# Adapter loads issued by GpSimd from its own DMA queue, between its diagonals, instead of by SyncE

## The chip, the cores and the metric

One core of one Trainium2 chip. The metric is the device time of one execution in microseconds (us). The core has TensorE (PE in the profile: matmuls; PEld: its weight loads), VectorE (DVE), ScalarE (ACT), GpSimd (POOL) and SyncE (SP, which only issues DMAs here). Engines run their own instruction streams and meet at semaphores: wait_ge(s, n) holds an engine until s has reached n. A DMA adds 16 to its semaphore when it has landed.

## The reference

For each of 8 samples b (256 rows, 1024 columns, float32):

```python
out1 = x @ W.T + b + (x @ sign) * coeff[b]    # sign = 2 * mask[b] - 1, W 1024x1024
x = x + out1
x = x + x @ weight[ids[b]].T                  # one of 8 adapters, 1024x1024
```

The masks are 8 x 1024 x 1024 int32, the adapters 8 x 1024 x 1024 float32; ids has one adapter number for each sample, known only on the device.

## The kernel before, in words

The first layer is h = x (I + W.T + coeff * sign), so for each sample a matrix M of 1024 x 1024 is made. Its rows come in 8 chunks k of 128 rows; chunk n of all 64 is a mask tile (`masks`, a ring of 4 slots; in the opening also two slots of `natural`). ScalarE turns it into signs (`sign`), VectorE adds the transposed W (`add_sum`, L654), and as float32 is kept as the sum of two float32r parts, ScalarE rounds it (`round_M`, L506) and VectorE takes the rest (`rest_M`, L662), which raises M_done. TensorE multiplies it with x in `first(n)` (24 matmuls, L387); `rest(k)` is the second half of the chunks of sample 1.

The second layer is out = h (I + w), w the transposed adapter of the sample. It comes in 8 units for each sample, 64 units g in all; each is 128 rows of the adapter, 512 KB, in four DMAs of 128 KB, each with 128 row pieces of 1 KB. Units go through `natural`, a ring of 4 slots (RING = 4). A unit's way: `load_unit(g)` issues its DMAs; `add_diagonal(g)` on GpSimd (L320) waits for them (natural_loaded) and adds ones to the diagonal; `turn_w(g)` on VectorE (L669) transposes 32 x 32 blocks in place; `round_w(g)` on ScalarE (L521) and `rest_w(g)` on VectorE (L673) write the two parts and raise w_done. The slot is free then, for unit g + 4. TensorE uses them in `second(b, t)` (L418, 24 matmuls each): t = 0 and 1 want the first four units of the sample, t = 2 and 3 the other four. `round_h` and `rest_h` (L685) stand between the two layers.

The order on each engine is written out by hand. The opening takes samples 0 and 1 together, 16 chunks in an order of its own (OPENING), with the first 11 units between them; from chunk 16 on (OPEN) a loop makes one chunk and one unit in each iteration. VectorE's order around the change is: add_sum(12), turn_w(0), add_sum(13), add_sum(14), add_sum(15), rest_M(12), turn_w(1), rest_w(0), turn_w(2), rest_M(13), rest_w(1), rest_w(2), turn_w(3), rest_M(14), rest_M(15), turn_w(4), rest_w(3), rest_h(0), turn_w(5), rest_w(4), rest_w(5), rest_h(1), turn_w(6), turn_w(7), rest_w(6), rest_w(7), turn_w(8), add_sum(16), turn_w(9), rest_x(2, 0), rest_w(8), rest_M(16), turn_w(10), rest_w(9), rest_w(10), add_sum(17), rest_x(2, 1), turn_w(11), rest_M(17). At the end it is turn_w(60), rest_w(59), ..., turn_w(63), rest_w(63).

SyncE issues all large DMAs in program order: x, W, masks, units and results. Each load waits for its slot: a mask for M_done, a unit for w_done of four units before (L224 reads the id from SBUF into a register, L227 issues). GpSimd makes the identity `ident`, adds it to the diagonal blocks of W (L330) and then does the 64 diagonals.

Of the kernel before, what the change touches and what calls it, by code (L numbers as in the profile page):

```python
# [5 lines left out]
P = 128  # L6
SQ = 32
GRP = P // SQ
# [7 lines left out]
DMA = 16  # L16
RING = 4
# [12 lines left out]
def build(nc, x, coeff, ids, mask, W, bias, weight, out):  # L30
    B, S, D = x.shape
    K = D // P
    ST = S // P
    Q = D // GRP
    HALF = D // 2
    CHUNKS = B * K
# [12 lines left out]
    with ExitStack() as ctx:  # L49
        def sb(name, shape, dt):  # L50
            return ctx.enter_context(nc.sbuf_tensor(name, shape, dt))

        def sem(name):
            return ctx.enter_context(nc.semaphore(name))
# [5 lines left out]
        ids_row = sb("ids_row", [1, B], I32)  # L60

        natural = sb("natural", [P, RING, D], F32)
# [23 lines left out]
        ids_loaded = sem("ids_loaded")  # L86
# [3 lines left out]
        natural_loaded = [sem(f"natural_loaded{i}") for i in range(RING)]  # L90
# [10 lines left out]
        M_done = sem("M_done")  # L101
# [3 lines left out]
        w_done = sem("w_done")  # L105
        x_turned = sem("x_turned")
# [10 lines left out]
        def chunk_of(n):  # L117
            return OPENING[n] if n < OPEN else (n // K, n % K)
# [5 lines left out]
        def mask_place(n):  # L124

            if n >= OPEN:
                return masks[:, n % RING, :], mask_loaded[n % RING], n // RING
            r = n % OPEN_RING
            tile = masks[:, r, :] if r < RING else natural[:, r - 2, :].bitcast(I32)
            return tile, mask_loaded[r], n // OPEN_RING + 1  # L130
# [30 lines left out]
        def unit_landed(g):  # L161
            return DMA * GRP * (g // RING + 1)


        def x_arrives(b):
            return natural[:, :ST, :] if b == 1 else x_nat[:, :, :]
# [8 lines left out]
        def half_count(b, half):  # L175
            return 2 * half + b if b < 2 else 2 * b + half
# [15 lines left out]
        @block.sync  # L192
        def _(sp):
            def load_W(k):
                sp.dma_start(W_nat[:, k, :].rearrange("p (t i) -> p t i", i=P),
                             W[:, k * P:(k + 1) * P].rearrange("(t p) i -> p t i", p=P)).then_inc(W_loaded[k], DMA)

            def load_mask(n):
                b, k = chunk_of(n)
                tile, loaded, _ = mask_place(n)  # L200
                if n >= OPEN:
                    sp.wait_ge(M_done, n - RING + 1)
                elif n >= OPEN_RING:
                    sp.wait_ge(M_done, n - OPEN_RING + 1)
                sp.dma_start(tile, mask[b, k * P:(k + 1) * P, :]).then_inc(loaded, DMA)

            def load_x(b, half):
                if b >= 2:

                    sp.wait_ge(x_turned, half_count(b - 1, half) + 1 if b > 2 else 3)  # L210
                at = slice(half * HALF, (half + 1) * HALF)
                sp.dma_start(x_arrives(b)[:, :, at], x[b, :, at].rearrange("(s p) i -> p s i", p=P)
                             ).then_inc(x_staged[half] if b == 1 else x_loaded[half], DMA)

            def load_unit(g):
                if g == 0:
                    sp.wait_ge(ids_loaded, DMA)
                    sp.wait_ge(x_turned, 4)
                if g in (2, 3):

                    sp.wait_ge(M_done, 9 + g)
                if g >= RING:
                    sp.wait_ge(w_done, g - RING + 1)
                who = sp.value_load(ids_row[0:1, g // K:g // K + 1], min_val=0, max_val=weight.shape[0] - 1)  # L224
                m = g % K
                for a in range(GRP):
                    sp.dma_start(natural[a * SQ:(a + 1) * SQ, g % RING, :].rearrange("r (c f) -> r c f", f=Q),  # L227
                                 weight[bass.ds(who, 1), m * P:(m + 1) * P, a * Q:(a + 1) * Q]
                                 .rearrange("a (c r) f -> r (a c) f", r=SQ)).then_inc(natural_loaded[g % RING], DMA)

            def store(b, t):
                q, s = t // ST, t % ST
                sp.wait_ge(out_taken, 4 * b + t + 1)
                sp.dma_start(out[b, s * P:(s + 1) * P, q * HALF:(q + 1) * HALF], out_sb[:, t % 2, :]
                             ).then_inc(stored[t % 2], DMA)

            load_x(0, 0)
            load_W(0)
            load_mask(0)
            load_W(1)  # L240
            load_mask(1)
            load_mask(2)
            load_mask(3)
            load_W(2)
            load_x(1, 0)
            load_mask(4)
            load_mask(5)
            load_W(3)
            load_W(4)
            load_mask(6)  # L250
            load_mask(7)
            load_x(0, 1)
            load_W(5)
            load_x(1, 1)
            load_mask(8)
            load_mask(9)
            load_mask(10)
            load_W(6)
            load_W(7)
            load_mask(11)  # L260
            load_mask(12)
            load_unit(0)
            load_mask(13)
            load_mask(14)
            load_mask(15)
            load_unit(1)
            load_unit(2)
            load_unit(3)
            load_unit(4)
            load_mask(OPEN)  # L270
            load_unit(5)
            load_mask(OPEN + 1)
            load_unit(6)
            load_x(2, 0)
            load_unit(7)
            load_x(2, 1)
            load_unit(8)
            load_unit(9)
            load_unit(10)
            store(0, 0)  # L280
            load_unit(11)
            load_mask(OPEN + 2)
            store(0, 1)
            load_unit(12)
            load_unit(13)
            store(0, 2)
            store(0, 3)
            load_mask(OPEN + 3)

            for n in range(OPEN, CHUNKS + 2):  # L290
                b, i = n // K, n % K
                if n + RING < CHUNKS:
                    load_mask(n + RING)
                if n - 2 < CHUNKS:
                    load_unit(n - 2)
                if i == 2 and b + 1 < B:
                    for half in range(2):
                        load_x(b + 1, half)
                if i - 1 in T_OUT and b <= B:
                    store(b - 1, T_OUT[i - 1])  # L300
                if i == 0 and 3 <= b:
                    store(b - 2, 2)
                if i == 1 and 3 <= b:
                    store(b - 2, 3)
            for t in range(4):
                store(B - 1, t)
            for t in range(2):
                sp.wait_ge(stored[t], DMA * 2 * B)

        @block.gpsimd  # L310
        def _(pool):
            def add_diagonal(g):
                m = g % K
                at = slice(m // 2 * SQ, (m // 2 + 1) * SQ)
                row = natural[at, g % RING, m % 2 * P:m % 2 * P + SQ]
                one = ident[at, at]
                diag = bass.AP(row.tensor, row.offset, [row.ap[0], (Q + SQ, GRP), (1, SQ)])
                ones = bass.AP(one.tensor, one.offset, [one.ap[0], (0, GRP), (1, SQ)])
                pool.wait_ge(natural_loaded[g % RING], unit_landed(g))
                nc.gpsimd.tensor_tensor(diag, diag, ones, ALU.add).then_inc(w_diag_added, 1)  # L320

            nc.gpsimd.memset(ident[:, :], 0.0).then_inc(ident_steps, 1)
            pool.wait_ge(ident_steps, 1)
            nc.gpsimd.affine_select(out=ident[:, :], in_=ident[:, :], compare_op=ALU.not_equal, fill=1.0, base=0,
                                    pattern=[[-1, P]], channel_multiplier=1).then_inc(ident_steps, 1)
            pool.wait_ge(ident_steps, 2)
            for k in range(K):
                pool.wait_ge(W_loaded[k], DMA)
                diag = W_nat[:, k, k * P:(k + 1) * P]
                nc.gpsimd.tensor_tensor(diag, diag, ident[:, :], ALU.add).then_inc(W_diag_added, 1)  # L330
            pool.wait_ge(W_diag_added, K)
            for g in range(CHUNKS):
                if g:
                    pool.wait_ge(w_diag_added, g)
                add_diagonal(g)

        @block.tensor
        def _(pe):
# [468 lines left out]
```

## Time and profile before

| what | us |
|---|---|
| median of 3 runs | 404.85 (403.4 to 412.76) |
| the profiled execution | 403.49 |
| its span in the profile | 401.4 |
| TensorE busy | 392.9 (98%) |
| VectorE busy | 352.3 (88%) |
| ScalarE busy | 256.2 (64%) |
| GpSimd busy | 53.7 (13%) |
| DMA: bytes, mean rate | 88.56 MB, 221 GB/s |

The span runs from the first to the last instruction of the profiled execution; its own time is 2.1 us longer. Busy is time in which an engine executes; waiting, and issuing DMAs, are not busy. An engine's idle time is put down to what released it. Matmuls overlap in the records, so their durations are not to be added up: TensorE's pace is read from starts. In the chain, each piece is what the next one had to wait for.

### The profile page before, as it was taken

The page shows a single profiled execution, that of the slowest core. Times are in us where ns is not written, and L with a number is a line of the kernel's source. Part 1 is how long each engine was busy: PE and PEld are TensorE (multiplying, and loading weights), DVE is VectorE, ACT ScalarE, POOL GpSimd, SP SyncE. Part 2 cuts the span into 40 slices and gives each one's busy share as a digit, 9 for nine tenths or more (in the row PEclk, how much of TensorE's full clock was granted, in tenths as well). Part 3 has the DMA queues.
Part 4 walks back from the last instruction along what each step waited for, and adds up shares of the span by engine and source line. Part 5 has one row for each costly group of instructions (what it writes and reads, how often), then busy time and mean ns, then how long its engine had stood idle before and what let it go on. Part 6 is the DMA issues. An engine that isn't in the chain of part 4 may idle for free.

```text
span 401.4 us, 7261 instructions
## 1 busy us (share of the span) xinstructions
PE 392.9 (98%) x2578; PEld 359.8 (90%) x2578; DVE 352.3 (88%) x344; ACT 256.2 (64%) x321; POOL 53.7 (13%) x78
## 2 busy tenths in 40 slices
PE   7898999999999999999999999999999999999996
PEld 7898999888999999999999999999999999999885
DVE  0699899999999899989998999988998999988830
ACT  2799876766665766678566586656675685664521
POOL 1021110010021202110111111001000112111000
PEclk9999999999999999999999999999999999999999
DMA  8999877979999999999989996999579999745411
GB/s 224 374 314 315 300 153 195 236 186 249 260 251 251 232 234 232 255 215 225 206 258 223 233 225 219 257 251 250 146 214 243 221 220 210 223 132 149 140 52 52
DMA packets 64629, 88.56 MB, mean 221 GB/s; under 512 B 7250, under 2 KB 48210, under 8 KB 64594
## 3 DMA queue, kind: packets, MB, share of 16 engines
q1 hardware_dynamic: 63360, 88.10, 88.4%
q8 instruction: 20, 0.33, 0.4%
q10 hardware_dynamic: 1234, 0.01, 0.2%
q14 instruction: 15, 0.12, 0.1%
HBM read 79.70 MB, written 8.39 MB: 219 GB/s over the span
## 4 chain that ended last, share of the span: by engine, by line
PE 85%; DVE 9%; ACT 3%; DMA 2%; issue 1%; SPq 0%; DVEq 0%
PE second_ps L418 38%; PE first_ps L387 37%; PE first_ps L418 6%; PE turn_ps L370 3%; DVE masks L654 2%; DMA masks<-in_mask_Bx4096x_ik_dram 2%; ACT masks L491 1%; ACT WT L486 1%; DVE natural L669 1%; DVE M_lo L662 1%; DVE w_lo_left L673 1%; DVE h_lo L662 1%; DVE h_lo L685 1%; DVE w_lo_right L662 1%; PE turn_ps L350 1%
## 5 line engine op out<-in xcount | busy, mean ns | idle before, releaser
L387 PE MATMUL first_ps<-x_lo,M_hi 128*128 128x256 f32 x416 | 118.4, 285 | 0.0
L387 PE MATMUL first_ps<-x_hi,M_lo 128*128 128x256 f32 x416 | 117.7, 283 | 0.0
L387 PE MATMUL first_ps<-x_hi,M_hi 128*128 128x256 f32 x416 | 117.7, 283 | 0.0
L506 ACT CAST M_hi<-masks 128x1024 fp32r<-128x1024 f32 (+1 forms) x57 | 57.6, 1011 | 79.7 <-DVE masks L654 42.1
L654 DVE SCALAR_TENSOR_TENSOR masks<-masks,coeffs,WT 128x1024 f32<-128x1024 f32 x60 | 77.0, 1290 | 13.5 <-ACT WT L486 13.5
L320 POOL TENSOR_TENSOR natural<-natural,ident 32x128 f32<-32x128 f32 x64 | 46.7, 730 | 289.2 <-DMA natural<-in_L_cond_weight_dram 289.2
L387 PEld LDWEIGHTS first_ps<-x_lo,M_hi 128*128 128x128 f32 x416 | 79.7, 192 | 1.1 <-ACT out_sb L544 0.2
L387 PEld LDWEIGHTS first_ps<-x_hi,M_hi 128*128 128x128 f32 x416 | 79.7, 192 | 0.9
L387 PEld LDWEIGHTS first_ps<-x_hi,M_lo 128*128 128x128 f32 x416 | 79.7, 192 | 0.0
L669 DVE STREAM_TRANSPOSE natural<-natural 128x1024 f32<-128x1024 f32 x64 | 78.7, 1232 | 0.7 <-POOL natural L320 0.7
L662 DVE TENSOR_TENSOR M_lo<-masks,M_hi 128x1024 fp32r<-128x1024 f32 (+1 forms) x57 | 66.5, 1166 | 10.9 <-ACT M_hi L506 10.9
L491 ACT ACTIVATE masks<-masks 128x1024 f32<-128x1024 int32 x60 | 62.8, 1055 | 3.5 <-DMA masks<-in_mask_Bx4096x_ik_dram 3.5
L521 ACT CAST w_hi_left<-natural 128x1024 fp32r<-128x1024 f32 x32 | 33.6, 1050 | 18.1 <-DVE natural L669 17.6
L418 PE MATMUL second_ps<-w_hi_right,h_lo 128*128 128x512 f32 x112 | 44.1, 394 | 0.0
L418 PE MATMUL second_ps<-w_hi_right,h_hi 128*128 128x512 f32 x112 | 43.7, 391 | 0.0
L418 PE MATMUL second_ps<-w_hi_left,h_lo 128*128 128x512 f32 x112 | 43.7, 390 | 0.0
L418 PE MATMUL second_ps<-w_hi_left,h_hi 128*128 128x512 f32 x112 | 43.7, 390 | 0.0
L418 PE MATMUL second_ps<-w_lo_right,h_hi 128*128 128x512 f32 x112 | 43.7, 390 | 0.0
L418 PE MATMUL second_ps<-w_lo_left,h_hi 128*128 128x512 f32 x112 | 43.6, 389 | 0.0
L673 DVE TENSOR_TENSOR w_lo_right<-natural,w_hi_right 128x1024 fp32r<-128x1024 f32 x32 | 42.0, 1316 | 0.7 <-ACT w_hi_right L521 0.7
L673 DVE TENSOR_TENSOR w_lo_left<-natural,w_hi_left 128x1024 fp32r<-128x1024 f32 x32 | 41.3, 1292 | 0.3 <-ACT w_hi_left L521 0.2
L521 ACT CAST w_hi_right<-natural 128x1024 fp32r<-128x1024 f32 x32 | 33.6, 1054 | 8.9 <-DVE natural L669 6.5
(77 smaller groups left out, 542.9 us busy)
## 6 DMA issues: line engine op xcount, KB each, us to landing
natural<-in_L_cond_weight_dram SPq DMA_DIRECT2D x256, 128.0 KB, 5.6
masks<-in_mask_Bx4096x_ik_dram SPq DMA_DIRECT2D x60, 512.0 KB, 9.1
out_dram<-out_sb SPq DMA_DIRECT2D x32, 256.0 KB, 4.7
x_nat<-in_x_dram SPq DMA_DIRECT2D x14, 512.0 KB, 7.5
W_nat<-in_L_cond_W_dram SPq DMA_DIRECT2D x8, 512.0 KB, 8.1
natural<-in_mask_Bx4096x_ik_dram SPq DMA_DIRECT2D x4, 512.0 KB, 8.9
natural<-in_x_dram SPq DMA_DIRECT2D x2, 512.0 KB, 9.6
bias_col<-in_L_cond_b_dram ACTq DMA_DIRECT2D x4, 1.0 KB, 6.8
```

The source lines that it names most:

```text
L320: nc.gpsimd.tensor_tensor(diag, diag, ones, ALU.add).then_inc(w_diag_added, 1)
L350: done = nc.tensor.transpose(turned_W[:, t * P:(t + 1) * P], W_nat[:, k, t * P:(t + 1) * P], ident[:, :])
L370: done = nc.tensor.transpose(turned_x[:, k, s * P:(s + 1) * P], x_arrives(b)[:, s, at:at + P], ident[:, :])
L387: done = nc.tensor.matmul(acc(b, u), left, right, start=(k == 0 and u % 2 == 0 and j == 0), stop=(k == K - 1 and u % 2 == 1 and j == 2))
L418: done = nc.tensor.matmul(out_ps(b, t), left, right, start=(u == 0 and j == 0), stop=(u == K - 1 and j == 2))
L491: nc.scalar.activation(tile.bitcast(F32), tile, ACT.Copy, scale=2.0, bias=-1.0).then_inc(sign_done, 1)
L506: done = nc.scalar.copy(part.rearrange("p u (a j) -> p a u j", j=SQ), whole[:, :, u0:u0 + part.shape[1], :])
L521: nc.scalar.copy(w_part(w_hi, g), turned_unit(g)).then_inc(w_hi_done, 1)
L654: nc.vector.scalar_tensor_tensor(out=tile, in0=tile, scalar=coeffs[:, b:b + 1], in1=WT[:, k, :], op0=ALU.mult, op1=ALU.add).then_inc(sum_d ...
L662: done = nc.vector.tensor_tensor(part.rearrange("p u (a j) -> p a u j", j=SQ), whole[:, :, u0:u0 + part.shape[1], :], rounded.rearrange("p ...
L669: nc.vector.transpose(natural[:, g % RING, :], natural[:, g % RING, :]).then_inc(w_turned, 1)
L673: nc.vector.tensor_tensor(w_part(w_lo, g), turned_unit(g), w_part(w_hi, g).bitcast(F32), ALU.subtract).then_inc(w_done, 1)
```

## The change

load_unit moves, with its waits, from SyncE's program to GpSimd's. The DMAs are the same in number, size and address. Two waits of unit 0 (ids_loaded, x_turned 4) stand ahead of the loop. GpSimd issues units 0 to 3, then does diagonals 0 and 1, and from there a load and a diagonal alternate: load g + 3 stands behind diagonal g. On SyncE nothing stands in the place of the 64 calls; the rest keeps its order. The programs of TensorE, ScalarE and VectorE are the same.

```diff
@@ sync: load_unit is taken out, and its 64 calls; two of the places
             load_mask(11)
             load_mask(12)
-            load_unit(0)
             load_mask(13)
             load_mask(14)
             load_mask(15)
-            load_unit(1)
...
                 if n + RING < CHUNKS:
                     load_mask(n + RING)
-                if n - 2 < CHUNKS:
-                    load_unit(n - 2)
@@ gpsimd
+            def load_unit(g):
+                if g in (2, 3):
+
+                    pool.wait_ge(M_done, 9 + g)
+                if g >= RING:
+                    pool.wait_ge(w_done, g - RING + 1)
+                who = pool.value_load(ids_row[0:1, g // K:g // K + 1], min_val=0, max_val=weight.shape[0] - 1)
+                m = g % K
+                for a in range(GRP):
+                    nc.gpsimd.dma_start(natural[a * SQ:(a + 1) * SQ, g % RING, :].rearrange("r (c f) -> r c f", f=Q),
+                                        weight[bass.ds(who, 1), m * P:(m + 1) * P, a * Q:(a + 1) * Q]
+                                        .rearrange("a (c r) f -> r (a c) f", r=SQ)
+                                        ).then_inc(natural_loaded[g % RING], DMA)
...
             pool.wait_ge(W_diag_added, K)
+            pool.wait_ge(ids_loaded, DMA)
+
+            pool.wait_ge(x_turned, 4)
+            for g in range(RING):
+                load_unit(g)
             for g in range(CHUNKS):
                 if g:
                     pool.wait_ge(w_diag_added, g)
                 add_diagonal(g)
+                if g >= 1 and g + 3 < CHUNKS:
+                    load_unit(g + 3)
```

GpSimd before, from the last diagonal block of W to the diagonals of units 0 to 4 (L330 adds to W_nat, L320 to a unit in `natural`):

```order
L330 TENSOR_TENSOR W_nat<-W_nat,ident 128x128 [waits W_loaded7]
L320 TENSOR_TENSOR natural<-natural,ident 32x4x32 [waits natural_loaded0,W_diag_added]
L320 TENSOR_TENSOR natural<-natural,ident 32x4x32 [waits natural_loaded1,w_diag_added]
L320 TENSOR_TENSOR natural<-natural,ident 32x4x32 [waits natural_loaded2,w_diag_added]
L320 TENSOR_TENSOR natural<-natural,ident 32x4x32 [waits natural_loaded3,w_diag_added]
L320 TENSOR_TENSOR natural<-natural,ident 32x4x32 [waits natural_loaded0,w_diag_added]
```

Each diagonal waits only for its own unit and for the diagonal before it. GpSimd now, from diagonal 1 on (L288 is the diagonal, L296 reads the id, L299 issues; the DMAs are those of unit 4):

```order
L288 TENSOR_TENSOR natural<-natural,ident 32x4x32 [waits natural_loaded1,w_diag_added]
L296 TENSOR_LOAD ids_row [waits w_done]
L296 ISA x2
L299 ISA
L299 DMA natural<-in_L_cond_weight_dram 32x4x256
L299 ISA
L299 DMA natural<-in_L_cond_weight_dram 32x4x256
L299 ISA
L299 DMA natural<-in_L_cond_weight_dram 32x4x256
L299 ISA
L299 DMA natural<-in_L_cond_weight_dram 32x4x256
L288 TENSOR_TENSOR natural<-natural,ident 32x4x32 [waits natural_loaded2,w_diag_added]
```

Ahead of diagonals 0 and 1 stand four loads of the same kind as this one, and diagonal 2 stands behind the wait for w_done and behind the four DMAs of unit 4. So it goes on up to unit 63.

SyncE before, around the load of unit 0 (L205 is a mask, L224 and L227 the unit):

```order
L205 DMA masks<-in_mask_Bx4096x_ik_dram 128x1024 [waits M_done]
L224 TENSOR_LOAD ids_row [waits x_turned,ids_loaded]
L224 ISA x2
L227 ISA
L227 DMA natural<-in_L_cond_weight_dram 32x4x256
L227 ISA
L227 DMA natural<-in_L_cond_weight_dram 32x4x256
L227 ISA
L227 DMA natural<-in_L_cond_weight_dram 32x4x256
```

SyncE now, in the same place:

```order
L195 DMA W_nat<-in_L_cond_W_dram 128x8x128 x2
L205 DMA natural<-in_mask_Bx4096x_ik_dram 128x1024 [waits M_done]
L205 DMA masks<-in_mask_Bx4096x_ik_dram 128x1024 [waits M_done] x6
L212 DMA x_nat<-in_x_dram 128x2x512 [waits x_turned] x2
L218 DMA out_dram<-out_sb 128x512 [waits out_taken]
L205 DMA masks<-in_mask_Bx4096x_ik_dram 128x1024 [waits M_done]
```

The masks follow one another, and the wait for x_turned and the issues of the units are gone from between them.

## Rows read from the trace of the kernel before

**Rows 1.** The page: busy time of TensorE; 40 slices of 10 us, granted clock.
```profile
PE 392.9 (98%) x2578; PEld 359.8 (90%) x2578; DVE 352.3 (88%) x344; ACT 256.2 (64%) x321; POOL 53.7 (13%) x78
...
PEclk9999999999999999999999999999999999999999
```

**Rows 2.** Stretches: busy time of each engine (instructions), granted clock, DMA share, GB/s.
```profile
104.00:371.00 267.00, 267.00 (x1738) 244.83 (x1738) 252.12 (x237) 174.28 (x212) 38.23 (x48) 1.00 0.95 222
```

**Rows 3.** The chain that ended last, in order of time: start us, us, what.
```profile
70.96 3.15 DVE h_lo L685 x8
...
74.15 11.19 PE first_ps L418 x48
...
98.04 6.06 PE first_ps L387 x48
...
167.44 2.87 PE first_ps L387 x24
...
214.08 2.87 PE first_ps L387 x24
...
371.00 27.24 PE second_ps L418 x120
```

**Rows 4.** Timeline of VectorE: start us, us, engine, line, instruction, tiles.
```profile
51.90 1.23 DVE L669 STREAM_TRANSPOSE natural<-natural 128x1024 f32<-128x1024 f32 x1
...
59.19 1.17 DVE L673 TENSOR_TENSOR w_lo_left<-natural,w_hi_left 128x1024 fp32r<-128x1024 f32 x1
60.29 1.23 DVE L669 STREAM_TRANSPOSE natural<-natural 128x1024 f32<-128x1024 f32 x1
...
64.82 1.23 DVE L669 STREAM_TRANSPOSE natural<-natural 128x1024 f32<-128x1024 f32 x1
...
68.62 1.23 DVE L669 STREAM_TRANSPOSE natural<-natural 128x1024 f32<-128x1024 f32 x1
69.79 1.18 DVE L673 TENSOR_TENSOR w_lo_left<-natural,w_hi_left 128x1024 fp32r<-128x1024 f32 x1
...
74.02 1.23 DVE L669 STREAM_TRANSPOSE natural<-natural 128x1024 f32<-128x1024 f32 x1
...
98.57 1.23 DVE L669 STREAM_TRANSPOSE natural<-natural 128x1024 f32<-128x1024 f32 x1
99.73 1.18 DVE L662 TENSOR_TENSOR M_lo<-masks,M_hi 128x1024 fp32r<-128x1024 f32 x1
...
382.79 2.41 DVE L673 TENSOR_TENSOR w_lo_right<-natural,w_hi_right 128x1024 fp32r<-128x1024 f32 x2
```

**Rows 5.** Timeline of SyncE's queue: the DMAs of one unit.
```profile
64.63 1.81 SPq L227 DMA_DIRECT2D natural<-in_L_cond_weight_dram  x4
```

**Rows 6.** Waits, ScalarE's for a mask and SyncE's: us in total, times, longest.
```profile
ACT masks L491 <- DMA masks<-in_mask_Bx4096x_ik_dram: 3.5, 1, 3.5
...
SPq L205 <- DVE M_lo L662: 53.5, 26, 4.8
...
SPq L224 <- DVE w_lo_left L673: 28.8, 26, 5.1
```

**Rows 7.** Line L320, GpSimd's diagonals: ns min/median/max, first and last start.
```profile
L320 POOL TENSOR_TENSOR natural<-natural,ident x64: 448/535/1549, 47.9 to 377.9; 32x128 f32<-32x128 f32 x64
```

**Rows 8.** The page, L320: busy us, mean ns, idle before and its releaser.
```profile
L320 POOL TENSOR_TENSOR natural<-natural,ident 32x128 f32<-32x128 f32 x64 | 46.7, 730 | 289.2 <-DMA natural<-in_L_cond_weight_dram 289.2
```

**Rows 9.** Lines L224 and L227, SyncE reads an id, issues DMAs; their landing.
```profile
L224 SPq TENSOR_LOAD <-ids_row x64: 262/267/640, 40.6 to 371.7; - x64
L224 SPq FUSED_REGOPS  x64: 152/152/181, 41.1 to 372.0; - x64
L224 SPq SEQ_ASSERT  x64: 18/18/28, 41.4 to 372.2; - x64
...
DMA to landing us min/median/max: 2.5/5.6/12.8
```

**Rows 10.** Timeline of GpSimd: the last diagonal of W.
```profile
41.97 0.46 POOL L330 TENSOR_TENSOR W_nat<-W_nat,ident 128x128 f32<-128x128 f32 x1 [2.52 <-DMA W_nat<-in_L_cond_W_dram]
```

More of the change, by code:

```diff
@@ L213, in load_x @@
                              ).then_inc(x_staged[half] if b == 1 else x_loaded[half], DMA)
[L215 to L229, printed above, removed]
             def store(b, t):
@@ L265, in _ @@
             load_mask(15)
-            load_unit(1)
-            load_unit(2)
-            load_unit(3)
-            load_unit(4)
             load_mask(OPEN)
-            load_unit(5)
             load_mask(OPEN + 1)
-            load_unit(6)
             load_x(2, 0)
-            load_unit(7)
             load_x(2, 1)
-            load_unit(8)
-            load_unit(9)
-            load_unit(10)
             store(0, 0)
-            load_unit(11)
             load_mask(OPEN + 2)
             store(0, 1)
-            load_unit(12)
-            load_unit(13)
             store(0, 2)
```

## The prediction

> **What bounds the kernel now.** I read the page's sums first, then the stretches, the chain, and only then the engines around the change. TensorE is busy 98% of the 401.4 us span and its granted clock stands at the top digit (9: full, the 2.4 GHz level) in all 40 slices, the ones with gaps at the start included [rows 1]. In the 267 us from 104 to 371 it has no gap at all, while VectorE is busy 252.12 us of them [rows 2]. So there is nothing to win there. The chain says what is late elsewhere: up to 74.15 us it runs through VectorE (its rests of h end there, and only then does the first second(0, 0) start); at 98.04 come 48 matmuls in 6.06 us where 48 take 5.75 later [rows 3]: TensorE reaches chunk 17 when VectorE has just made it (99.73 + 1.18 = 100.91) [rows 4]. So in the opening, from 42 to 101 us, TensorE has next to no stock, and a delay of VectorE is a delay of the end. After that VectorE runs ahead. TensorE's pace there: 214.08 - 167.44 = 46.64 us for a sample, which has 8 units, 5.83 us a unit [rows 3].
>
> **What the change removes.** SyncE loses 256 adapter DMAs and 64 loads of an id. It spent 1.81 us on the four DMAs of a unit [rows 5], and what it mostly does is wait for slots: 53.5 us for masks' slots, 28.8 for those of left-half units; and ScalarE, the only engine that reads a mask first, waited 3.5 us for one, once [rows 6]. Masks that leave earlier find nobody waiting: worth 0. The first 41 us are the same program. In bytes nothing changes.
>
> In a sentence of its own: the Trainium skill ("DMA: Bandwidth & Descriptors", section "Issuing engines are not separate DMA queues") says that spreading DMAs over issuing engines saves only time of the issuing sequencer; by it the gain is that same 0, and the waits of SyncE above agree.
>
> **What it adds on GpSimd.** Two things: work, and an order. Three durations are needed.
> D, a diagonal: minimum 0.448 us, median 0.535, mean 0.730 [rows 7, 8]. I take 0.6.
> v, the id: on SyncE 267 + 152 + 18 ns, with gaps 0.77 us to the first DMA [rows 9]. Some of it can lie beside the issue before it: 0 to 0.77, I take 0.5.
> g, one adapter DMA issued from GpSimd: the trace has none. It is 128 row pieces of 1 KB. From below: SyncE needs 0.45 us for each (1.81 / 4) [rows 5]. From above: GpSimd takes 0.448 us undisturbed, and 0.730 on average, for an addition with 128 elements a partition [rows 7, 8, 10]; if it has to work through 128 pieces to be read and 128 to be written, that is 2 x 0.448 = 0.90 us, or 2 x 0.730 = 1.46 where VectorE disturbs it. I take 0.9, the undisturbed value, nearest to the row of the engine that does the work. A gain below 0.45 is not excluded by a row; its case is among the rivals.
> So a load L = 4 x 0.9 + 0.5 = 4.1 us, and a unit costs GpSimd U = 4.1 + 0.6 = 4.7 us. That is under the 5.83 us of TensorE: the steady part holds. The threshold is g = (5.83 - 0.6 - 0.5) / 4 = 1.18 us.
>
> **The opening, step by step.** GpSimd has added its last diagonal of W at 41.97 + 0.46 = 42.5 us [rows 10], and x_turned is at 4 by then. (L0 is the load of unit 0, D0 its diagonal.) Four loads stand ahead of D0 (loads 2 and 3 wait for M_done 11 and 12, there at about 50.8, when L2 is due at 50.7). L0 to L3 end at 42.5 + 16.4 = 58.9, D0 at 59.5. VectorE wants transpose 0 at 51.90 [rows 4]: it is 7.6 us late, and its three sums and the rest of M behind it too. From here each load waits for w_done of four units back, and diagonal g+1 stands behind load g+3. Lateness of VectorE at each transpose, against the starts of before (where the same group shows them):
> w_done 1 (60.36 + 7.6 = 68.0), L4 to 72.1, D2 72.7; transpose 2 was at 60.29: 12.4 late.
> w_done 2 76.1, L5, D3 80.8 against 64.82: 16.0.
> L6 to 84.9, D4 85.5 against 68.62: 16.9. The rests of h and second(0, 0) follow: 74.15 becomes 91.
> w_done 4 87.9, L7, D5 92.6 against 74.02: 18.6.
> By the same steps (starts of before 80.84, 82.0, 85.89, 88.21 and 92.74) transpose 6 is 18.9 late, 7 22.4, 8 25.6, 9 28.0 and 10 31.7; and L13 from 126.8 to 130.9, D11 131.5 against 98.57: 32.9. These 14 loads stand one behind another with VectorE's work between. Chunk 17 is made behind transpose 11, so TensorE is 32.9 us late at 101. Afterwards a unit each 4.7 us is enough, and nothing is regained, as TensorE is full.
> **The end.** Units 60 to 63 now wait for each other: with L61 from 365.2 on, L62 and L63 (in times of before) GpSimd is done at 381, unit 63 lands some 2.5 us later (the shortest landing) [rows 9], and its last rest falls near 388, where before it was 385.2 [rows 4] and second(7, 2) wanted it at 371.00 + 3 x 5.45 = 387.4 [rows 3]. 1 us by that, 3 with the ScalarE steps between; I take 3.
> Sum: the profiled execution took 403.5 us with a span of 401.4; 403.5 + 32.9 + 3 = 439.4, with the unpriced hand-overs 440. Against the median of the runs, 404.85, that is 1.087.
>
> **The rivals.**
> A, GpSimd becomes the bound of the whole kernel (g over 1.18). For it: mean diagonals of 0.730 where 0.448 is possible, so an instruction of GpSimd is held up while VectorE works, and VectorE is busy 94% of the time. At g = 1.3, L = 5.7 and U = 6.3: the 14 loads cost 14 x 1.6 = 22.4 more, some 50 units 0.47 each = 24, the end 2 more: 403.5 + 55.3 + 24 + 5 = 488. At g = 1.46: 403.5 + 64.3 + 50 x 1.11 + 5 = 528. Against it: nothing shows yet that issuing a DMA, which reads no tile, is held up as an addition is.
> Beside it stands a rule: the Trainium skill ("SBUF — State Buffer", "Who interferes with whom" and the box on the trap before it) says that descriptors of GpSimd's DMAs are held up by VectorE's two-port modes, and that a two-input operation of VectorE only locks out a GpSimd operation that reads SBUF. By the first half this is case A; by the second the diagonals suffer and the loads don't. All of VectorE's operations on 1024 columns take 1.2 us here, none is shorter for its form [rows 4], which speaks for the second.
> B, GpSimd issues at SyncE's rate (g = 0.45, L = 2.3). The same steps give 0.4 late at transpose 0, 3.4 at 2, 5.2 at 3 to 7, 7 at 9, 9 at 10 and 11: 403.5 + 9 + 1 = 413.5.
> C, not slower: GpSimd only hands a DMA over (0.1 us) and works it off beside the diagonals. Place: the four loads ahead of diagonal 0. They decide from L = 2.2 us (42.5 + 8.8 + 0.6 = 51.9). With L = 0.9 only diagonals 2, 3 and 10 come late, as they stand behind a wait for w_done: 3 us, so 406.5, no change. Nothing says that the traffic of a queue of its own is faster; SyncE's 3.5 us of a late mask come before the change.
> D, the clock: in the gaps of before it does not fall [rows 1]. With gaps of 5 to 8 us among 61 to 135 us it could be granted the 1.2 GHz level for part of that; but TensorE has only 40 us of work there, in 73 us, so at half clock throughout it would cost 7 at most. It belongs to the upper side of every case.
>
> **How the numbers follow.** The forecast's case, g from 0.6 to 1.18, gives 425 to 465: 0.55. A 0.22, B 0.15, C 0.08. What can be told from no change is about 2%, 413 us: C lies within, and B at the line, of which I count 0.02 within. Faster by over 2% needs 397 us, under what TensorE is busy for plus its start: 0.01. So slower 0.89, same 0.10. The range takes B in at its lower end and A up to about g = 1.3: 413 to 495.
>
> **What would show it.** GpSimd's DMA instructions near 0.9 us each, four loads in a row from 42.5 to about 59, the first diagonal behind them; VectorE waiting for diagonals at transposes 0, 2, 3, 5, 7 to 11; gaps of TensorE of 3 to 7 us between 61 and 135, adding up to some 33 us; then none until the end, and a pace of 46.6 us a sample. A pace above it says A; a first diagonal before 52 says C. If VectorE's own operations grow longer, the two engines hold each other up, which the sum has not.

## The result, and the profile after

The changed kernel takes 428.82 us (median of 5 runs, 428.52 to 431.74) against 405.97 of the kernel before, measured beside it: 1.060 times the time, 95% interval 1.055 to 1.065. The profiled execution took 428.62 us, with a span of 426.6; before it was 403.49 and 401.4.

The page after (sums; granted clock in slices of 10.7 us; the two DMA queues with packets, MB and share of 16 engines; then groups: busy us, mean ns, idle before them and what ended it):

```profile
PE 399.6 (94%) x2578; PEld 364.8 (86%) x2578; DVE 353.8 (83%) x344; ACT 256.3 (60%) x321; POOL 202.8 (48%) x334
...
PEclk9999997799989999999999999999999999999999
...
q1 hardware_dynamic: 26496, 54.53, 42.1%
q0 software_dynamic: 12288, 33.57, 32.6%
...
L299 POOL DMA_DIRECT2D natural<-in_L_cond_weight_dram x256 | 141.3, 552 | 163.6 <-issue 131.3
...
L658 DVE STREAM_TRANSPOSE natural<-natural 128x1024 f32<-128x1024 f32 x64 | 79.1, 1236 | 28.3 <-POOL natural L288 28.3
...
L288 POOL TENSOR_TENSOR natural<-natural,ident 32x128 f32<-32x128 f32 x64 | 55.4, 866 | 6.6 <-DMA natural<-in_L_cond_weight_dram 4.4
```

TensorE's busy time went from 392.9 to 399.6 us [rows 1], and 25 us of span came on top: it has gaps. The granted clock stands at 9 in all slices but three, which read 7, 7 and 8. GpSimd has 256 DMA instructions of 552 ns, and VectorE's transposes now have 28.3 us of waiting for GpSimd in front of them; before it was 0.7. That is the loss. The stretches say where (TensorE's busy time comes first, the clock stands ahead of the DMA share):

```profile
61.00:100.00 39.00, 29.16 (x165) 26.37 (x163) 29.03 (x39) 17.24 (x30) 16.24 (x30) 0.87 0.56 155
100.00:140.00 40.00, 31.69 (x179) 27.96 (x180) 31.55 (x27) 20.13 (x22) 23.74 (x40) 0.96 0.70 173
...
200.00:394.00 194.00, 194.00 (x1264) 177.94 (x1263) 181.60 (x173) 126.29 (x156) 106.67 (x170) 1.00 0.78 212
```

From 61 to 140 us TensorE stands still for 18 of 79 us; from 200 to 394 it is full, as between 104 and 371 before [rows 2]. Its gaps and its 6.7 us of extra busy time lie in this stretch, and all that the span has grown by comes from there and from the end. GpSimd's queue in the opening:

```profile
41.16 0.47 POOL L312 TENSOR_TENSOR W_nat<-W_nat,ident 128x128 f32<-128x128 f32 x1 [1.68 <-DMA W_nat<-in_L_cond_W_dram]
43.30 2.38 POOL L299 DMA_DIRECT2D natural<-in_L_cond_weight_dram  x4 [1.67 <-issue]
46.33 2.39 POOL L299 DMA_DIRECT2D natural<-in_L_cond_weight_dram  x4 [0.65 <-issue]
50.66 1.79 POOL L299 DMA_DIRECT2D natural<-in_L_cond_weight_dram  x3 [1.94 <-DVE M_lo L651]
...
54.06 2.39 POOL L299 DMA_DIRECT2D natural<-in_L_cond_weight_dram  x4 [0.64 <-issue]
56.47 1.00 POOL L288 TENSOR_TENSOR natural<-natural,ident 32x128 f32<-32x128 f32 x2
66.49 2.39 POOL L299 DMA_DIRECT2D natural<-in_L_cond_weight_dram  x4 [9.02 <-issue]
68.94 0.44 POOL L288 TENSOR_TENSOR natural<-natural,ident 32x128 f32<-32x128 f32 x1
74.14 2.39 POOL L299 DMA_DIRECT2D natural<-in_L_cond_weight_dram  x4 [4.76 <-DVE w_lo_left L662]
76.54 0.47 POOL L288 TENSOR_TENSOR natural<-natural,ident 32x128 f32<-32x128 f32 x1
```

Four loads stand in a row from 43.30 to 56.45, and D0 and D1 only behind them. The third load, L2, stands 1.94 us for M_done, as its slot still held a mask. Behind D1 lie 9.02 us without an instruction: GpSimd waits until w_done has reached 1 and then reads the id. L4 is issued from 66.49 to 68.88, and D2, whose unit has landed by then (the row has no wait for a DMA), comes at 68.94. VectorE in the same time (in brackets: idle before, and what ended it):

```profile
56.98 1.25 DVE L658 STREAM_TRANSPOSE natural<-natural 128x1024 f32<-128x1024 f32 x1 [5.21 <-POOL natural L288]
...
64.07 1.18 DVE L662 TENSOR_TENSOR w_lo_left<-natural,w_hi_left 128x1024 fp32r<-128x1024 f32 x1
69.42 1.25 DVE L658 STREAM_TRANSPOSE natural<-natural 128x1024 f32<-128x1024 f32 x1 [4.17 <-POOL natural L288]
...
77.05 1.25 DVE L658 STREAM_TRANSPOSE natural<-natural 128x1024 f32<-128x1024 f32 x1 [3.01 <-POOL natural L288]
...
80.86 1.23 DVE L658 STREAM_TRANSPOSE natural<-natural 128x1024 f32<-128x1024 f32 x1
...
87.35 1.25 DVE L658 STREAM_TRANSPOSE natural<-natural 128x1024 f32<-128x1024 f32 x1 [1.01 <-POOL natural L288]
...
121.33 1.25 DVE L658 STREAM_TRANSPOSE natural<-natural 128x1024 f32<-128x1024 f32 x1 [0.57 <-POOL natural L288]
```

The rest of w of unit 0 ends at 64.07 + 1.18 = 65.25, transpose 2 stands behind D2 at 69.42. Between them lie 1.24 us until the first DMA, 2.4 us of issuing and the diagonal. The same repeats: transposes 0, 2, 3, 4, 5 and 11 start 5.1, 9.1, 12.2, 12.2, 13.3 and 22.8 us later than in the kernel before [rows 4]. The chain hands this to TensorE:

```profile
123.74 4.63 PE first_ps L376 x24
128.37 5.46 PE second_ps L407 x24
...
145.04 2.87 PE first_ps L376 x24
...
191.69 2.87 PE first_ps L376 x24
```

Chunk 17 starts at 123.74; before, 48 matmuls from 98.04 covered chunks 16 and 17 and second(1, 0) followed at 104.1. Second(1, 0) starts now at 128.37, 24.3 us later. From there the pace is 191.69 - 145.04 = 46.65 us a sample, before 46.64 [rows 3], and the end adds 0.9.

### The profile page after: what moved, and what is told of

It is laid out like the page before. It is cut to its first block, busy times and chain, and to the rows that moved or that the text cites. A ratio compares the mean times of both kernels' runs of the same rounds, so it can differ in the third digit from the quotient of the medians.

```text
span 426.6 us, 7260 instructions
## 1 busy us (share of the span) xinstructions
PE 399.6 (94%) x2578; PEld 364.8 (86%) x2578; DVE 353.8 (83%) x344; ACT 256.3 (60%) x321; POOL 202.8 (48%) x334
## 3 DMA queue, kind: packets, MB, share of 16 engines
q1 hardware_dynamic: 26496, 54.53, 42.1%
q0 software_dynamic: 12288, 33.57, 32.6%
## 4 chain that ended last, share of the span: by engine, by line
PE 67%; DVE 12%; issue 9%; POOL 4%; ACT 3%; DMA 3%; POOLq 2%; SPq 0%; DVEq 0%; ACTq 0%
PE first_ps L376 32%; PE second_ps L407 31%; DVE natural L658 3%; PE turn_ps L359 3%; POOL natural L299 2%; DVE w_lo_left L662 2%; DVE masks L643 2%; DMA masks<-in_mask_Bx4096x_ik_dram 2%; POOL natural L288 1%; DVE w_lo_right L662 1%; POOLq L296 1%; DVE M_lo L651 1%; ACT masks L480 1%; ACT WT L475 1%; DMA natural<-in_L_cond_weight_dram 1%
## 5 line engine op out<-in xcount | busy, mean ns | idle before, releaser
L299 POOL DMA_DIRECT2D natural<-in_L_cond_weight_dram x256 | 141.3, 552 | 163.6 <-issue 131.3
L658 DVE STREAM_TRANSPOSE natural<-natural 128x1024 f32<-128x1024 f32 x64 | 79.1, 1236 | 28.3 <-POOL natural L288 28.3
L643 DVE SCALAR_TENSOR_TENSOR masks<-masks,coeffs,WT 128x1024 f32<-128x1024 f32 x60 | 81.1, 1359 | 13.6 <-ACT WT L475 13.6
L288 POOL TENSOR_TENSOR natural<-natural,ident 32x128 f32<-32x128 f32 x64 | 55.4, 866 | 6.6 <-DMA natural<-in_L_cond_weight_dram 4.4
L662 DVE TENSOR_TENSOR w_lo_right<-natural,w_hi_right 128x1024 fp32r<-128x1024 f32 x32 | 40.5, 1267 | 0.0
```

Of the source, the lines that this page charges most:

```text
L299: nc.gpsimd.dma_start(natural[a * SQ:(a + 1) * SQ, g % RING, :].rearrange("r (c f) -> r c f", f=Q), weight[bass.ds(who, 1), m * P:(m + 1) ...
L643: nc.vector.scalar_tensor_tensor(out=tile, in0=tile, scalar=coeffs[:, b:b + 1], in1=WT[:, k, :], op0=ALU.mult, op1=ALU.add).then_inc(sum_d ...
L658: nc.vector.transpose(natural[:, g % RING, :], natural[:, g % RING, :]).then_inc(w_turned, 1)
L662: nc.vector.tensor_tensor(w_part(w_lo, g), turned_unit(g), w_part(w_hi, g).bitcast(F32), ALU.subtract).then_inc(w_done, 1)
```

## The experiments

All kernels are timed beside the kernel before. The ratios are those to it; times are medians.

### One diagonal more ahead of each load

```diff
-                if g >= 1 and g + 3 < CHUNKS:
-                    load_unit(g + 3)
+                if g >= 2 and g + 2 < CHUNKS:
+                    load_unit(g + 2)
```

> The changed kernel, but load g + 2 instead of load g + 3 stands behind diagonal g, so that three diagonals instead of two are done when GpSimd first waits for a slot. The same DMAs from the same queue. Theory O (the order): VectorE is late because diagonal g + 1 stands behind a load that waits for w_done (and behind its 1.2 us of reading the id and 2.4 us of issuing). With one more diagonal ahead only the 5 us in front of diagonal 0 and some 2 us later stay: about 410 us, VectorE's waits for diagonals down from 28 us to about 7. Rival Q (the queue: loads from GpSimd's software queue land late or disturb the masks): nothing changes, 427 to 430. Rival W (GpSimd's 203 us of work itself, wherever it stands): 425 or more.

413.15 us, ratio 1.020 (1.015 to 1.024). The same DMAs from the same queue, in another place among the diagonals: two thirds of the loss are gone. For these two thirds it is the order, not the queue (Q) and not the amount of work (W). 3 us more than expected are left, and VectorE's waits for diagonals are 10.7 us, not 7. 5.2 of them are the forecast ones in front of transpose 0. The next longest has another reason:

```profile
67.06 2.39 POOL L299 DMA_DIRECT2D natural<-in_L_cond_weight_dram  x4 [5.79 <-issue]
...
76.40 0.45 POOL L288 TENSOR_TENSOR natural<-natural,ident 32x128 f32<-32x128 f32 x1 [3.55 <-DMA natural<-in_L_cond_weight_dram]
```
```profile
76.88 1.25 DVE L658 STREAM_TRANSPOSE natural<-natural 128x1024 f32<-128x1024 f32 x1 [2.55 <-POOL natural L288]
```

D4 waited 3.55 us for unit 4, whose last DMA was issued by 69.45 and which landed some 7 us later; transpose 4 is 2.55 us late by it.

### GpSimd issues units 12 to 63 only

```diff
+                if g + 3 >= 12 and g + 3 < CHUNKS:
+                    load_unit(g + 3)
```

SyncE keeps load_unit(0) to load_unit(11) in the places of the kernel before.

> SyncE issues units 0 to 11 as in the kernel before, GpSimd units 12 to 63 as in the changed one (load g + 3 behind diagonal g). Semaphores of their own for the two kinds. Theory O: in the steady part the 3.6 us of a load and a diagonal fit in TensorE's 5.83 us a unit; what stays is load 12 in front of diagonal 10 (3 us) and the end: 407 us, at most 409. Rival Q: 52 of the 64 units come through the software queue, so 52/64 of the 23 to 25 us are there: 423. Rival W: the same 423.

410.56 us, ratio 1.014 (1.010 to 1.018). Two stretches:

```profile
74.00:104.00 30.00, 27.71 (x134) 23.45 (x133) 24.50 (x27) 16.16 (x23) 8.16 (x14) 0.95 0.81 201
...
140.00:371.00 231.00, 231.00 (x1503) 211.71 (x1503) 219.40 (x209) 152.15 (x188) 124.63 (x199) 1.00 0.82 218
```

231 us without a gap of TensorE, while 81% of the adapter bytes come from GpSimd: in the steady part the change is free. Q and W fall again. What is lost is lost at L12 ahead of D10, issued from 94.28, and behind it:

```profile
97.22 1.25 DVE L692 STREAM_TRANSPOSE natural<-natural 128x1024 f32<-128x1024 f32 x1 [3.77 <-POOL natural L326]
...
104.12 1.25 DVE L692 STREAM_TRANSPOSE natural<-natural 128x1024 f32<-128x1024 f32 x1 [0.99 <-POOL natural L326]
```

Transpose 11 starts at 104.12, 5.55 us later than before [rows 4], and the span is 407.3, 5.9 us longer. So the place was as expected, but load 12 cost more than the 3 us put down for it: the median is 3.6 us above the 407, and 1.6 above the bound of 409.

### GpSimd issues units 0 to 11 only

```diff
+                if g >= 1 and g + 3 < 12:
+                    load_unit(g + 3)
```

> The complement: GpSimd issues units 0 to 11 as in the changed kernel, SyncE units 12 to 63 as in the kernel before. Theory O: nearly the whole loss is there, as 12 of the 14 loads that stand in front of VectorE are: 424 us. Rival Q: 12/64 of the loss, 409. Rival W: 409.

424.24 us, ratio 1.048 (1.043 to 1.053), as expected. 12 of 64 units carry 19.6 of some 24 us. The two parts, 4.8% and 1.4%, add up to about the whole of 6.0%.

### The wait without the load

```diff
                 add_diagonal(g)
+                if g >= 1 and g + 3 < CHUNKS:
+                    pool.wait_ge(w_done, g)
```

in the kernel before, where SyncE issues everything.

> The kernel before (SyncE issues every load), with the waits for w_done of the changed kernel put between GpSimd's diagonals, but no id and no DMA on GpSimd: diagonal g + 1 waits until w_done has reached g. It separates the wait from the work behind it. Theory O in its narrow form: the wait alone costs under 1 us (diagonals 2 and 10 come some 0.3 to 0.7 us late), the price is wait plus 3.6 us of load: 404 to 406 us, as the kernel before. Rival O2 (the wait itself is the price, whatever is behind it): most of the loss of units 4 on, 415 or more.

406.31 us, ratio 1.006 (1.001 to 1.010). VectorE's waits for diagonals:

```profile
DVE natural L671 <- POOL natural L320: 2.4, 5, 0.8
```

2.4 us in five places. The wait alone is cheap (0.1 to 1.0% by the interval), as w_done of a unit comes just before the transpose that the diagonal is for; the price is the id and the four DMAs behind it.

### The id read once for each sample

```diff
-                who = pool.value_load(ids_row[0:1, g // K:g // K + 1], min_val=0, max_val=weight.shape[0] - 1)
+                if g % K == 0:
+                    who_of[g // K] = pool.value_load(ids_row[0:1, g // K:g // K + 1], min_val=0, max_val=weight.shape[0] - 1)
+                who = who_of[g // K]
```

> The changed kernel, but the id is read into a register once for each sample (8 reads instead of 64), the rest and its order as they are. Between the end of a rest of w and the first DMA lie 1.2 us in the changed kernel; the read should be about 0.9 of it. Theory O: VectorE stands behind some 10 of these reads one after another, so about 10 us go: 418 us, and between 0.2 and 0.4 us are left between w_done and the DMA. Rival I (only the issuing of the DMAs counts, the read lies beside other work): under 2 us, 427.

421.48 us, ratio 1.040 (1.033 to 1.046): 7.3 us less, not 10. VectorE's last rest before L4, and L4:

```profile
63.52 1.18 DVE L666 TENSOR_TENSOR w_lo_left<-natural,w_hi_left 128x1024 fp32r<-128x1024 f32 x1
```
```profile
65.36 2.37 POOL L303 DMA_DIRECT2D natural<-in_L_cond_weight_dram  x4 [6.41 <-DVE w_lo_left L666]
```

64.70 to 65.36 is 0.66 us, where it was 1.24: the read costs 0.58 us on this path, and 0.66 are left between a semaphore and a DMA. Some 11 of these one behind another give 6.4 of the 7.3 us. The diagonals' mean also fell, from 866 to 712 ns; why is not shown. Rival I falls.

### Diagonal 0 ahead of load 3

```diff
-            for g in range(RING):
+            for g in range(3):
                 load_unit(g)
...
                 add_diagonal(g)
+                if g == 0:
+                    load_unit(3)
```

> The changed kernel, but diagonal 0 stands between load 2 and load 3, not behind load 3; all other places as they are. Theory O: transpose 0 is 3 us earlier (2.1 us late instead of 5.1), all that hangs behind it too, so 3 us less: 425 us. If transpose 0 is not where the loss begins (the chain starts at transpose 2, behind the wait), nothing: 428.5.

426.57 us, ratio 1.052 (1.046 to 1.059); by the ratios 3 us less than the changed kernel, by the medians 2.3. The intervals of the two ratios overlap, but no run of one kernel reaches those of the other, and the trace has the step: transpose 0 starts at 54.12 instead of 56.98, transpose 11 at 118.67 instead of 121.33. The loss begins at transpose 0, as the prediction had it.

### Eight DMAs for a unit

```diff
-                for a in range(GRP):
-                    nc.gpsimd.dma_start(natural[a * SQ:(a + 1) * SQ, g % RING, :]
...
+                for a in range(GRP):
+                    for half in range(2):
+                        nc.gpsimd.dma_start(natural[a * SQ:(a + 1) * SQ, g % RING, half * 2 * Q:(half + 1) * 2 * Q]
...
```

> The changed kernel, but each unit in eight DMAs of 64 row pieces instead of four of 128: the same bytes and pieces, 512 DMAs. It tells what GpSimd's 0.60 us for a DMA is made of and how steeply the time follows it. If it is a fixed price for each DMA (F): 4.8 us for a load, 7.1 us less than what a unit has with its read and diagonal (1.2 + 4.8 + 0.9 against TensorE's 5.83), the opening loses another 14 x 2.4 = 34 us and the steady part some more: 470 to 485 us, a pace over 46.6 us a sample. If it goes by pieces (P): 0.30 us each, 428 to 432.

491.53 us, ratio 1.212 (1.204 to 1.220). Its DMA instruction, and one unit's eight of them:

```profile
L300 POOL DMA_DIRECT2D natural<-in_L_cond_weight_dram x512: 533/536/682, 43.4 to 464.6; - x171
```
```profile
60.17 4.79 POOL L300 DMA_DIRECT2D natural<-in_L_cond_weight_dram  x8 [0.65 <-issue]
```

With 64 row pieces a DMA takes 536 ns, with 128 it took 552 (group of L299 above), and 4.79 / 8 = 0.60 us from start to start, as 2.39 / 4 was. For these two sizes it is a fixed price for each DMA (F). The time came out 6 us above the upper end of F's 470 to 485; VectorE waits 104.4 us in all for diagonals, in 48 places, and the mean granted clock fell to 0.933. The chain no longer runs through TensorE in the steady part:

```profile
201.05 3.14 DVE h_lo L676 x8
...
399.66 3.14 DVE h_lo L676 x8
```

The same step of four samples later: 198.61 / 4 = 49.7 us a sample, above the 46.6 of TensorE.

### The three remedies together

Id once a sample, D0 ahead of L3, load g + 2 behind diagonal g.

> The changed kernel with the three remedies together: the id once for each sample, diagonal 0 ahead of load 3, and load g + 2 instead of g + 3 behind diagonal g. GpSimd's queue and its 0.60 us a DMA stay. Theory O: VectorE waits for a diagonal for under 2 us in all, so the time of the kernel before, 404 to 408 us, up to 2 us of it for units that land late in the opening. Rival Q (some 5 to 8 us of the loss belong to the queue itself: landings, masks, the clock): 410 to 413. Nothing says it would be faster than the kernel before: TensorE is full in both.

409.35 us, ratio 1.010 (1.004 to 1.016). VectorE's waits and two of its transposes, and the load and diagonal that the second one stood for:

```profile
DVE natural L664 <- POOL natural L288: 5.8, 6, 2.9
```
```profile
53.35 1.25 DVE L664 STREAM_TRANSPOSE natural<-natural 128x1024 f32<-128x1024 f32 x1 [1.23 <-POOL natural L288]
...
93.30 1.25 DVE L664 STREAM_TRANSPOSE natural<-natural 128x1024 f32<-128x1024 f32 x1 [2.93 <-POOL natural L288]
```
```profile
83.06 2.18 POOL L303 DMA_DIRECT2D natural<-in_L_cond_weight_dram  x4
...
92.82 0.45 POOL L288 TENSOR_TENSOR natural<-natural,ident 32x128 f32<-32x128 f32 x1 [2.87 <-DMA natural<-in_L_cond_weight_dram]
```

5.8 us of waiting are left, and 4 of 23 us of the loss. D0 ends at 53.3 where VectorE was ready at 52.1, and D9 waited 2.87 us for a unit issued up to 85.2, which landed at 92.8. D0 still stands behind load 2, and that load waits for M_done, not for anything that D0 needs:

```profile
50.46 2.37 POOL L303 DMA_DIRECT2D natural<-in_L_cond_weight_dram  x4 [2.40 <-DVE w_lo_right L657]
```

The expectation of 404 to 408 was a little low. What is left is the opening's again: the last 120 matmuls of the chain start at 376.53, before at 371.00 [rows 3], and take 27.24 us in both. Whatever GpSimd's queue itself costs with its landings is, net, at most this 1%. Landings of that length are not its alone: in pool_from_12 a unit from SyncE's queue took 7.0 us on the chain and held up D8.

### SyncE held back, and the three once more

SyncE's program gets the waits of the kernel before, without id and DMA, in the places of the units.

```diff
+            def hold(g):
+                if g == 0:
+                    sp.wait_ge(ids_loaded, DMA)
+                    sp.wait_ge(x_turned, 4)
+                if g in (2, 3):
+                    sp.wait_ge(M_done, 9 + g)
+                if g >= RING:
+                    sp.wait_ge(w_done, g - RING + 1)
```

> The three remedies as before, and SyncE keeps, in the places where it issued units in the kernel before, the waits that stood ahead of them (no id, no DMA). So masks, x and results leave no earlier than in the kernel before. It asks where the last 1% comes from. Theory M (masks that leave early on the freed SyncE collide with units: a mask and unit 9 were both issued at 83 us, and diagonal 9 came 2.9 us late): VectorE's waits for diagonals fall from 5.8 us to about 2, and 2 us go: 404 to 407.5. Rival Q (the landing of GpSimd's own DMAs, whatever else is on the way): unchanged, 409.

> The kernel all_three, once more, beside the one with SyncE held back, on the same chip: 409.

410.55 us, ratio 1.012 (1.005 to 1.018), beside 410.24, 1.010 (1.005 to 1.016), for the same without the waits: no difference. VectorE waits 8.6 us for diagonals with the waits and 9.9 without. Masks that leave early are not what is left.

> The changed kernel, and SyncE keeps the waits of the kernel before in the places of the units. GpSimd's order, ids and DMAs are those of the changed kernel. Theory M as far as it touches the change: diagonals there wait 4.4 us in all for units that have not landed, so at most 1 us less, 427.5 to 429. If early masks are a real part of the loss (rival), 424 or less.

429.70 us, ratio 1.061 (1.053 to 1.068), as the changed kernel. VectorE's waits are 28.1 us, where they were 28.3. Theory M falls in both places. What the last 1% is made of was not separated further: late landings and D0's place behind load 2 both show in the rows, and no kernel here removes either alone.

## Why the prediction was right

Forecast 440 us, range 413 to 495, slower; measured 428.8. The sign, the place and the mechanism held; the main term, the opening, came out at 22.8 us where 32.9 were forecast.

- **Nothing to win.** Held. SyncE's freed time moved nothing (after_held), and TensorE was full where it was full before.
- **g, the price of a DMA: 0.9 us taken, 0.60 measured** from start to start (bounds 0.45 and 1.46). That is the step that was off. The reasoning doubled a price for 128 elements; eight_dmas_a_unit shows that the number of pieces hardly counts. The second mis-sized term is v: 0.5 us taken, 1.24 measured behind a wait, 0.65 between two loads and 0.25 behind a diagonal. So a load behind a wait costs 3.6 us, not 4.1, and one without a wait 2.6 to 3.0.
- **Two errors that pull against each other.** An estimate: with g alone put right, the prediction's own steps give 17.7 us at transpose 11, less than was measured; with g and v both put right they give 5.0, 9.3, 12.4, 12.4, 13.6 and 23.2 at transposes 0, 2, 3, 4, 5 and 11. So the steps were sound. That v was too small hid part of what g was too large by: with v right and g still 0.9 the steps give 37.9 us. That much of the nearness of 440 to 428.8 is luck.
- **The opening: 32.9 us predicted, 22.8 measured** at transpose 11. Diagonal by diagonal: 7.6, 12.4, 16.0, 16.9, 18.6 and 32.9 were forecast for transposes 0, 2, 3, 4, 5 and 11; 5.1, 9.1, 12.2, 12.2, 13.3 and 22.8 came. The transposes at which VectorE waits are the forecast ones. The four loads ahead of D0 take 56.5 - 41.6 = 14.9 us there instead of 16.4, 1.94 us of it the wait of L2 for M_done. The steps name that wait, but with 4.1 us a load it cost nothing, and rivals B and C leave it out: in the trace before, M_done reaches 11 at 49.6 us (48.96 + 0.68) and 12 at 50.8 (49.56 + 1.21), and loads 2 and 3 can't start ahead of these. With it B is 2.9 us late at transpose 0, not 0.4, and 11.8 at transpose 11, not 9; and C's four loads decide from 0.5 us a load, not 2.2.
- **The steady part.** U, 4.7 us forecast, under TensorE's 5.83; g smaller and v larger nearly cancel there (4 x 0.60 + 1.24 + 0.87 = 4.5 with the mean diagonal). The pace of 46.65 us shows it, and pool_from_12 by itself. Case A, with g over 1.18, didn't come; with v and the diagonal as measured its threshold would be (5.83 - 0.87 - 1.24) / 4 = 0.93 us, just above the 0.9 that the forecast took. eight_dmas_a_unit goes past it with 4.8 us for the DMAs of a unit, and there the pace is 49.7 us a sample.
- **The end: 3 us forecast, 0.9 measured.**
- **The upper end of the forecast's case.** 465 us for g = 1.18 is not what its sum gives: 440 + 14 x 4 x 0.28 = 456, and 463 with all 7 us of the clock. It decides nothing here, as 428.8 lies inside either way.
- **The clock**, left to the upper side with at most 7 us. After a gap of 5.7 us the level fell:

```profile
66.00:72.00 6.00, 0.34 (x3) 0.18 (x2) 2.58 (x3) 1.56 (x3) 2.65 (x5) 0.82 0.29 87
72.00:78.00 6.00, 5.09 (x24) 4.89 (x24) 2.99 (x3) 0.78 (x2) 3.34 (x7) 0.61 0.79 245
78.00:84.00 6.00, 4.48 (x25) 4.48 (x26) 6.00 (x10) 3.98 (x9) 2.21 (x4) 0.72 0.95 189
84.00:90.00 6.00, 6.00 (x40) 5.47 (x39) 4.97 (x9) 3.38 (x5) 2.69 (x5) 1.00 0.33 90
...
118.00:124.00 6.00, 2.67 (x20) 2.47 (x21) 5.42 (x6) 3.00 (x5) 4.88 (x9) 1.00 0.69 207
124.00:130.00 6.00, 6.00 (x32) 5.71 (x32) 6.00 (x6) 3.67 (x4) 3.98 (x6) 0.72 1.05 218
```

The column ahead of the DMA share is the clock: 0.82, 0.61, 0.72, then full. The dip from 66 to 84 lay in time in which VectorE set the pace (the chain has no matmuls from 46.9 to 123.7); a second one, from 124 on, behind 6 us in which TensorE worked for 2.67, took the 24 matmuls of chunk 17 to 4.63 us where 24 take 2.87 at full clock (chain above), with TensorE on the path: 1.7 us. Sum: 22.8 + 1.7 + 0.9 = 25.4, and the span grew by 25.2.
- **The rule on the port lock.** The Trainium skill ("SBUF — State Buffer", "Who interferes with whom") lets a two-input operation of VectorE lock out only a GpSimd operation that reads SBUF. The trace agrees with that half: GpSimd's DMA instructions take 550 to 692 ns, with VectorE busy for 181.6 of the 194 us from 200 to 394, and its diagonals 444 to 1546. Two-port modes, the other half, no run here tests.

```profile
L299 POOL DMA_DIRECT2D natural<-in_L_cond_weight_dram x256: 550/552/692, 43.3 to 402.6; - x128
...
DMA to landing us min/median/max: 2.8/4.7/10.5
```

- **Rival B** (0.45 us, 413.5) and **C** (no change) did not come; order_one_more and all_three reach 413 and 409 by another order, not by a cheaper DMA.

## What to carry to other kernels

An engine's queue is one line: an issue that waits for a buffer also holds up every small task behind it, and here the price was not the wait (0.6%, wait_only) but the 3.6 us between its end and the next diagonal, paid again in every turn of the loop ring slot, diagonal, transpose, rest. Before moving DMAs to an engine that also computes, ask what stands behind each, put ready tasks ahead of the waiting ones, hoist register reads, and use few large DMAs: GpSimd paid the same 0.60 us for 64 row pieces as for 128. Where the pace is set elsewhere the same move cost nothing here (231 us of pool_from_12), so it can be made for a part of the program.

## What the runs showed that was not expected

GpSimd's DMAs are moved in fewer packets: 12288 for 256 DMAs are 48 each, 2.7 KB on average, where SyncE's queue lost 63360 - 26496 = 36864 packets for the same bytes, 144 for each DMA. In eight_dmas_a_unit 16384 packets for 512 DMAs of 64 KB are 32 each. So 64 KB more cost 16 packets more, 4 KB each, four row pieces in one, and 16 packets belong to a DMA of either size; SyncE's 144 would be (an estimate) the same 16 and one for each of the 128 pieces.

The transfer itself takes less of the DMA engines. At the same pace and rate, from 140 to 371 us, they are busy 0.82 of the time in pool_from_12 (218 GB/s) and 0.93 before:

```profile
140.00:371.00 231.00, 231.00 (x1503) 211.81 (x1503) 218.02 (x209) 150.34 (x186) 31.28 (x42) 1.00 0.93 219
```

The kernel could not use it, as TensorE is full there. A unit's DMA landed in 4.7 us (median) after its issue, before in 5.6 [rows 9]; the changed kernel is also slower in the opening, so that this difference is not shown to be the queue's. And the price of a DMA on GpSimd, 0.55 us busy and 0.60 from start to start, is nearly the same for 64 and for 128 pieces.
